# Weights of later layers loaded in batches of eight during the scan, not in one run ahead of its first group

**Profiler page.** The page is one execution under the profiler, slowest core; times in us unless marked ns, Lnnn a source line. Parts: engine busy times, 40 slices in busy tenths (PEclk is TensorE's granted clock), DMA queues, the critical chain, the costliest instruction groups (busy, mean ns, idle before and its releaser), DMA issues. The chain is left out here.

```text
span 2273.2 us, 31017 instructions; the slowest of 8 cores (2262.1 to 2273.2 us)
## 1 busy us (share of the span) xinstructions
PE 1830.8 (81%) x11734; PEld 1010.0 (44%) x11734; DVE 1734.7 (76%) x1321; ACT 1153.9 (51%) x1987; POOL 1297.2 (57%) x635
## 2 busy tenths in 40 slices
PE   7897436888787878878888886758678999889998
PEld 3332123445454444444454442234223333368886
DVE  2798437999999999999999994459456776345666
ACT  3575344665748566675747641300113666635554
POOL 0142228999999999999999992115000111234563
PEclk9898758999999999999999998978889999999999
DMA  2368994361825345272725415394700000000000
GB/s 62 90 223 241 251 190 110 82 192 38 225 56 142 122 95 178 68 214 75 211 71 137 152 47 173 114 198 87 74 0 1 2 2 2 1 1 4 8 8 11
DMA packets 124754, 224.87 MB, mean 99 GB/s; under 512 B 55464, under 2 KB 62240, under 8 KB 124288
## 3 DMA queue, kind: packets, MB, share of 16 engines
q1 hardware_dynamic: 124608, 222.90, 37.9%
HBM read 151.86 MB, written 71.00 MB: 98 GB/s over the span
## 5 line engine op out<-in xcount | busy, mean ns | idle before, releaser
L733 POOL TENSOR_TENSOR b_hid<-b_hid,b_c_row 128x1024 f32<-128x1024 f32 x240 | 565.4, 2361 | 72.5 <-ACT b_carry L786 50.9
L879 PE MATMUL b_p_op<-b_diag_b,b_dtx_t 128*128 128x128 f32 x3072 | 401.2, 285 | 157.7 <-DVE b_hid L840 151.4
L879 PEld LDWEIGHTS b_p_op<-b_diag_b,b_dtx_t 128*128 128x128 f32 x3072 | 366.1, 195 | 322.5 <-DVE b_hid L840 177.3
L723 POOL TENSOR_TENSOR b_inp<-ahead_room,b_b_row 128x1024 f32<-128x1024 f32 x192 | 453.5, 2362 | 9.2 <-DMA b_b_row<-row_scratch 9.2
L927 PE MATMUL b_p_y<-b_hid,kept_ident 64*64 64x512 f32 x3072 | 375.8, 600 | 7.7 <-POOL b_hid L733 6.8
L840 DVE TENSOR_TENSOR_SCAN b_hid<-b_decay,b_carry,b_p_op 128x1024 f32<-128x1024 f32 x144 | 336.3, 2335 | 10.1 <-PE b_p_op L879 8.6
L840 DVE TENSOR_TENSOR_SCAN b_hid<-b_p_op,b_carry,b_inp 128x1024 f32<-128x1024 f32 x144 | 336.5, 2337 | 0.0
L786 ACT ACTIVATE b_carry<-b_hid 128x1 f32<-128x1 f32 x384 | 76.2, 199 | 346.8 <-DVE b_hid L840 343.2
L1634 DVE TENSOR_REDUCE g_part_max<-g_p_x 128x1 f32<-128x1024 f32 x128 | 153.7, 1216 | 87.2 <-PE g_p_x L1745 87.2
L782 ACT ACTIVATE b_decay<-ahead_room,ahead_a_neg 128x1024 f32<-128x1024 f32 x192 | 217.7, 1134 | 0.0
L782 ACT ACTIVATE b_p_op<-ahead_room,ahead_a_neg 128x1024 f32<-128x1024 f32 x192 | 211.6, 1102 | 0.1
(11 more groups left out here) (217 smaller groups left out, 2665.3 us busy)
## 6 DMA issues: line engine op xcount, KB each, us to landing
b_c_row<-row_scratch SPq DMA_DIRECT2D x80, 512.0 KB, 17.8
b_b_row<-row_scratch SPq DMA_DIRECT2D x64, 512.0 KB, 17.8
xs_scratch<-a_xs SPq DMA_DIRECT2D x16, 768.0 KB, 7.1
dt_scratch<-a_dt SPq DMA_DIRECT2D x16, 768.0 KB, 7.4
dtx_scratch<-a_dtx SPq DMA_DIRECT2D x16, 768.0 KB, 6.7
ahead_room<-dt_scratch SPq DMA_DIRECT2D x24, 512.0 KB, 5.8
ahead_room<-dtx_scratch SPq DMA_DIRECT2D x24, 512.0 KB, 4.8
ahead_room<-xs_scratch SPq DMA_DIRECT2D x24, 512.0 KB
```

The source lines that it names most:

```text
L723: pool.tensor_tensor(inp[:, turn % NI, :], dtx[:, g % 2, :], b_row[:, i, :], ALU.mult).then_inc(s["input_pool"], 1)
L733: pool.tensor_tensor(h, h, c_row[:, i, :], ALU.mult).then_inc(s["product_pool"], 1)
L879: mm = pe.matmul(p_op[:, u % NS, block_of(b)], dtx_t[:, g % 2, block_of(b)], diag_b[:, k, block_of(b)], start=True, stop=True)
```

**Starting point.**

| what | value |
| --- | --- |
| time, median of 3 runs | 2277.14 us (2274.1 to 2282.03) |
| profiled execution, span of the slowest core | 2273.2 us |
| spans of the 8 cores | 2262.1 to 2273.2 us |
| VectorE busy over the span | 1734.7 us (76%) |
| GpSimd busy over the span | 1297.2 us (57%) |
| TensorE busy over the span | 1830.8 us (81%) |
| VectorE busy from 297 to 1400 us, in which the scan lies | 1031.09 of 1103 us |
| first issue of a load of the scan (`b_row`) | 297.88 us |
| first scan instruction | 307.1 us |

**Task.**

```python
A = -jnp.exp(A_log)
def step(h, inp):
    dt_t, B_t, C_t, x_t = inp
    h = jnp.exp(dt_t[:, :, None] * A) * h + (dt_t * x_t)[:, :, None] * B_t[:, None, :]
    y_t = jnp.einsum('ben,bn->be', h, C_t)
    return (h, y_t)
...
y = ys.transpose(1, 0, 2) + xr * D
y = y * jax.nn.silu(z)
return y @ W_out
```

**Change tried.** The loads of the later layers' weights are taken from an iterator. Nothing of them is issued ahead of the loop any more. At the end of the body of every group g from 1 on that isn't the last block of its chunk (e < EB - 1, so g = 1, 3, 4, 6, 7, 9, 10, 12, 13, 15), SyncE issues the next eight, which places them behind the loads of `dtx` and `dt` for group g + 2 and ahead of the store of y for group g. Ten batches hold all 77; a call behind the loop issues what is left, here nothing. The wait for the zeroed tiles stays where it was, as does the wait for all of these loads at the end.

```diff
+import itertools
...
+KEPT_EACH = 8
...
             for n in POOL_STATES:
                 load_c_row(0, n)
             hold(sp, s["sp_go"], s["kept_zeroed"], len(kept.zeroed))
-            for dst, src in kept.loads:
-                sp.dma_start(dst, src, allow_slow_non_contiguous=True).then_inc(s["kept_loaded"], 16)
+            kept_loads = iter(kept.loads)
+
+            def load_kept(count):
+
+                for dst, src in itertools.islice(kept_loads, count):
+                    sp.dma_start(dst, src, allow_slow_non_contiguous=True).then_inc(s["kept_loaded"], 16)
+
             for g in range(GROUPS):
                 c, e = g // EB, g % EB
                 if g:
...
                 if e == EB - 1 and c + 2 < CHUNKS:
                     hold(sp, s["sp_go"], s["spread"], (c + 1) * EB * len(VECTOR_STATES))
                     ahead.load_c(sp, bc_d, c + 2, s[f"c{c % 2}"])
+                if g and e < EB - 1:
+                    load_kept(KEPT_EACH)
+            load_kept(None)
             store_y(GROUPS - 1)
             hold(sp, s["sp_go"], s["kept_loaded"], len(kept.loads) * 16)
```

**Outcome.** Run time went down by 0.7%.

The kernel after the change took 2260.85 us in the median (2259.24 to 2269.14, four runs), against 2277.53 us before (2274.10 to 2282.03, four runs). The ratio is 0.993 with a 95% interval of [0.9903, 0.9956]: faster by 16 us, with an interval from 10 to 22 us.

What follows compares the result with a forecast made beforehand. The prediction took VectorE to set the scan's pace, busy 837.74 of 850 us. From 2277.1 us it took off 11.5 for the removed wait and added 0.5 for small packets: 2266 us, range 2259 to 2273.

Steps and rivals of the forecast that it cites:

- the removed wait: TensorE's 10.6 us before group 1's skip term and most of VectorE's 12.4 us behind it go; taken as 11.5 us.
- That the gain reaches the end: After the stall VectorE has next to no slack to catch up (busy 837.74 of 850 us), so the gain stays.
- The step that missed: Only one place has VectorE waiting on a held-up load: group 1's xs, issued at 389.14 us behind 77 small loads.
- The price of a batch: Eight issues at 0.75 us each, 6 us of SyncE; a batch fits a 17 us gap behind group 1's loads.
- that of all batches together: Ten batches add 0.5 us to the total, for small packets between larger ones.
- The strongest way to be slower: Batches far over 6 us delay y's store; ScalarE, TensorE, VectorE wait, 2 us per batch: 2286 us; slower had chance 0.03.

**Why the prediction was right, and where one step missed.**

The main cause of the measured time: SyncE issues loads in program order, and before the change 77 small loads held it from 331.8 to 389.1 us. Behind them stood two loads that TensorE needs within 3 us of each other (at 381.2 and 383.4 us in the kernel after): xs for group 1, the input of the skip term x D, and the B rows of chunk 1. On the slowest core of the profiled execution TensorE waited 10.6 us, and VectorE, which sets the pace of the scan, waited 12.4 us behind it. On the mean of the eight cores VectorE's idle time from 350 to 450 us fell from 12.8 to 0.8 us with the change. With those two loads alone put ahead of the 77, which otherwise stayed where they were, it fell to 1.3 us.

- The forecast of 2266 us with a range of 2259 to 2273 us held the measured 2260.85 us. The prediction took 11.5 us for the removed wait. The traces have 12.2 us from the first scan instruction to group 3 (the first group of the second chunk), and 11.7 us on the mean span. The first ratio, 0.993, says 16 us, and a repetition, 0.9962 [0.9935, 0.9989], says some 9 us; both intervals hold 12. The rest of the 16 us is not explained by anything that differs between the traces: from group 3 to the last scan instruction the eight cores took 906.2 us both times.
- That the gain reaches the end was right. VectorE is busy 99% of the scan's steady part on either side, so nothing swallows it.
- The step that missed: the prediction found one place at which VectorE waits for something that a load held up, and named the load of xs alone as late there. The place was one, but two late loads met in it. With the load of xs alone put ahead of the 77 the ratio was 0.9989 [0.9967, 1.001], and VectorE's idle time fell only from 12.8 to 11.0 us: xs was there in time, and TensorE stood 4.9 to 10.6 us for the B rows instead, the next load in SyncE's order. A sum that had been worked out for that smaller change would have been wrong by more than half of it. The forecast held because the change moves everything behind the 77 forward at once; that this covered the load which the prediction left out was luck.
- The price of a batch was put at 6 us of SyncE, from the mean issue in the run of 77, and that of all batches together at 0.5 us of the total, a figure taken from no row. The first three batches took 4.4 to 4.7 us each, and the stretch from group 3 to the last scan instruction, in which nine of the ten batches lie, took 906.2 us before and after. The price was nothing that shows.
- The strongest way to be slower, batches that take much longer and hold up the store of y, didn't come. That the way exists was shown by one run of 77 behind the loads of group 1: GpSimd stood 19.8 us for a B row, from the first to the last scan instruction it took 1067.9 us against 1067.0 before and 1054.8 after the change, and the kernel was slower than before, ratio 1.0055 [1.0021, 1.0088]. What decides is when the next load behind the run is needed, not how the run is cut. One run of 77 behind the loads of group 0 gave 0.9952 [0.9926, 0.9977], and 38 of them back ahead of the loop gave 0.994 [0.9902, 0.9978].

The Trainium skill, in "DMA: Bandwidth & Descriptors", section "Rules for kernel authors", advises to issue a DMA early and to wait on its semaphore late. The traces agree for the scan's own loads: issued 57 us earlier, xs is waited for no longer. The 77 small loads were issued early too, though none is used before 1400 us, when the scan is over, and that is what made the others late. The same page, section "Issuing engines are not separate DMA queues", says that the sequencer time to start a DMA is usually small relative to the DMA itself. For one load of xs the trace agrees: its issue took 0.34 us, and TensorE could go on 5.6 us after the start of the issue. The sum isn't small: 77 issues of 0.4 to 4.6 us each were 57 us of SyncE's time.

**What to carry to other kernels.**

Where an engine waits for a load, look at the issuing queue's timeline for what stood ahead of it, and then read on behind it: the next loads in program order are as late, and their waits don't show while the first covers them. Work that nobody needs yet belongs behind every load that is needed soon, and may stand in one run if what follows it still lands in time. Compare the end of the run plus the landing with the first use, for each load behind it. The landing is no constant: on the eight cores the B rows of chunk 1 landed 4.0 to 5.8 us after their issue in the kernel before, behind the small loads, and 21.2 to 25.6 us after it in the kernel after the change, where they were issued near 333 us behind ten C rows of 512 KB. They were in time there, as TensorE needed them only at 383 us. When times of the slowest core scatter by more than the effect, measure one stretch on all cores, between two events of the same engine.

**What the runs showed of the hardware that was not expected.**

- The same 77 issues took 57 us from 331.8 us on in the kernel before, 0.74 us each, and 42.6 us (0.55 us each) from 407.98 us on, in the kernel with one run of 77 behind the loads of group 1. The pair of loads of w1 took 9.29 us in the first place and 1.04 us in the kernel after, at 407.58 us. In the first place ten C rows of 512 KB had just been issued and the DMA engines were busy nearly all the time; that they are the reason was not isolated.
- The wait cost TensorE its clock as well. On core 0 of the kernel before, in 5 us steps (columns: busy us and count of PE, PEld, DVE, ACT, POOL, then granted clock, DMA share, GB/s):

```profile
385.00:390.00 5.00, 0.00 (x0) 0.00 (x0) 5.00 (x4) 2.28 (x3) 5.00 (x3) 0.84 0.22 31
390.00:395.00 5.00, 0.30 (x4) 0.30 (x8) 0.49 (x1) 0.00 (x0) 1.64 (x1) 0.50 0.85 192
395.00:400.00 5.00, 4.63 (x32) 1.50 (x29) 0.00 (x0) 0.86 (x4) 0.41 (x1) 0.64 0.95 347
400.00:405.00 5.00, 4.60 (x40) 2.38 (x32) 2.14 (x1) 1.68 (x2) 4.26 (x2) 1.00 0.00 1
```

  The granted clock fell to 0.50, the lower of its two levels (1.2 and 2.4 GHz), while TensorE stood, and the eight matmuls of the skip term took 1.99 us there and 1.03 us after the change. VectorE stood for 12.4 us and TensorE for 10.6; how much of the difference is the clock was not isolated. The Trainium skill, in "TensorE: Matmul & The Clock Gate", section "What's actually happening", describes these two levels and says that an idle array is throttled to the lower; the trace agrees, with 0.50 from 390 to 395 us, behind 5 us in which no matmul ran.
